# Attention and feed-forward on eight cores: later low parts, and W_o's chunks in fewer steps

**Profiler page.** How to read it: one execution, slowest core, us unless ns; L and a number is a source line. 1 busy time by engine, 2 the same in 40 slices (tenths; PEclk the granted TensorE clock), 3 DMA queues, 4 the chain that set the end, 5 groups by cost and what they waited for, 6 DMA issues and landing times. The chain is left out here.

```text
span 319.9 us, 5303 instructions; the slowest of 8 cores (315.5 to 319.9 us)
## 1 busy us (share of the span) xinstructions
PE 279.5 (87%) x1988; PEld 212.9 (67%) x1988; DVE 216.7 (68%) x334; ACT 134.3 (42%) x223; POOL 115.5 (36%) x109
## 2 busy tenths in 40 slices
PE   0899999929999999999979979989896949999980
PEld 0377677827777777777855666767674639999970
DVE  0697568657799899985465996898998154641115
ACT  2885571245320121345362644567562056333220
POOL 2389174766730088671001230311410012432223
PEclk9999999987999999999975977999999878999996
DMA  6926704574899224699594389999200000000001
GB/s 121 355 82 129 200 2 132 197 235 155 251 265 262 82 101 188 178 258 385 138 241 112 116 242 254 265 237 239 56 0 2 0 0 2 0 2 1 2 0 66
DMA packets 15001, 44.41 MB, mean 139 GB/s; under 512 B 1952, under 2 KB 2464, under 8 KB 13216
## 3 DMA queue, kind: packets, MB, share of 16 engines
q1 hardware_dynamic: 14976, 44.07, 49.1%
HBM read 29.38 MB, written 14.68 MB: 138 GB/s over the span
## 5 line engine op out<-in xcount | busy, mean ns | idle before, releaser
L949 DVE TENSOR_TENSOR at_acc<-at_probs,at_acc 128x960 f32<-128x960 f32 (+14 forms) x60 | 48.5, 809 | 4.0 <-ACT at_probs L925 0.2
L925 ACT ACTIVATE at_probs<-ps 128x1024 f32<-128x1024 f32 (+7 forms) x64 | 38.4, 624 | 26.5 <-PE ps L833 25.8
L655 DVE TENSOR_TENSOR pj_run_max<-ps,pj_run_max 128x960 f32<-128x960 f32 (+14 forms) x60 | 39.9, 689 | 6.9 <-PE ps L446 6.3
L399 PE MATMUL ps<-xt_hi,wk_hi 128*128 128x512 f32 x64 | 29.6, 462 | 6.3 <-issue 6.3
L330 POOL TENSOR_TENSOR pj_rotated<-pj_rotated,pj_turned 128x512 f32<-128x512 f32 (+1 forms) x20 | 23.5, 1175 | 30.1 <-DVE pj_turned L643 30.1
L399 PE MATMUL ps<-wv_hi,xt_hi 128*128 128x512 f32 x64 | 30.0, 468 | 0.7 <-DVE wv_lo L612 0.7
L794 POOL TENSOR_TENSOR at_w_abs<-at_w_abs,at_w_scale 128x512 f32<-128x512 f32 x4 | 5.7, 1417 | 66.1 <-DVE at_w_abs L957 66.1
L1220 DVE SCALAR_TENSOR_TENSOR v_all<-ps,s_gu,v_all 128x256 f32<-128x256 f32 x16 | 7.7, 484 | 31.7 <-PE ps L1123 30.1
L441 PE MATMUL ps<-pj_q_diag,pj_k_hi 128*128 128x256 f32 (+8 forms) x100 | 27.6, 343 | 0.9 <-DVE pj_run_max L655 0.6
L1099 POOL TENSOR_TENSOR ff_fuse_lo<-v_all,ff_fuse_hi 128x256 fp32r<-128x256 f32 x16 | 15.0, 937 | 37.0 <-ACT ff_fuse_hi L1175 37.0
L534 ACT ACTIVATE pj_k_hi<-pj_rotated 128x512 fp32r<-128x512 f32 x16 | 10.1, 634 | 43.3 <-POOL pj_rotated L330 43.3
(11 more groups left out here) (161 smaller groups left out, 665.6 us busy)
## 6 DMA issues: line engine op xcount, KB each, us to landing
parts<-pj_k_hi SPq DMA_DIRECT2D x32, 256.0 KB, 5.4
parts<-pj_k_lo SPq DMA_DIRECT2D x16, 256.0 KB, 6.0
xt_hi<-parts SPq DMA_DIRECT2D x5, 768.0 KB, 10.9
xt_lo<-parts SPq DMA_DIRECT2D x5, 768.0 KB, 13.0
v_all<-w_t SPq DMA_DIRECT2D x12, 256.0 KB, 8.5
x_raw<-x_t SPq DMA_DIRECT2D x6, 512.0 KB, 8.2
w_i<-w_ffn SPq DMA_DIRECT2D x4, 768.0 KB, 12.3
wk_hi<-parts SPq DMA_DIRECT2D x3, 768.0 KB, 11.3
```

Source lines behind the costliest of these rows:

```text
L399: last = nc.tensor.matmul(to, lhs, rhs, start=(k == 0 and n == 0), stop=(k == KC - 1 and n == 2))
L655: nc.vector.tensor_tensor(there, here, there, ALU.max).then_inc(max_taken, 1)
L925: nc.scalar.activation(to, here[:, :, :, seen(e)], ACT.Exp, scale=SCALE).then_inc(exp_done, 1)
L949: nc.vector.tensor_tensor(a, p, a, ALU.add).then_inc(added, 1)
```

**Old kernel.**

| what | value |
| --- | --- |
| median of 3 runs | 320.19 us (319.49 to 320.77) |
| profiled execution: its own time | 321.99 us |
| profiled execution: span of its slowest core (core 3) | 319.9 us |
| span of all cores | 315.5 to 319.9 us |
| mean granted TensorE clock of the cores | 0.937 to 0.944 of full speed |
| busy, share of the span | PE 87%, DVE 68%, ACT 42%, POOL 36% |
| POOL's additions for K0 units 1 to 3 start at | 58.27, 61.56, 64.81 us |
| POOL's subtractions for K0 units 0 to 2 start at | 57.02, 60.31, 63.59 us |
| VectorE's gap before the swaps of K1 units 0 to 3 | 0.84, 1.14, 0.84, 0.84 us |

**Reference program.**

```python
def _ternary_dequant(w):                      # for w_q, w_k, w_v, w_o
    wg = w.reshape(O, g, GROUP_SIZE)          # GROUP_SIZE 128
    scale = jnp.clip(jnp.mean(jnp.abs(wg), axis=-1, keepdims=True), EPS)
    wn = wg / scale
    q = jnp.where(wn > 0.5, 1.0, jnp.where(wn < -0.5, -1.0, 0.0))
    return (q * scale).reshape(O, I)

q, k, v = heads of x @ w.T                    # q and k then rotated (rope)
scores = jnp.einsum('bhqd,bhkd->bhqk', q, k) * scale       # causal mask
y = jnp.einsum('bhqk,bhkd->bhqd', softmax(scores), v)
x = _layernorm(x + y @ w_o.T)
x = _layernorm(x + _L0_ffn_ref(x, ...))       # silu(x Wg) * (x Wu), then Wd
```

**Change tried.** The low parts of the third tokens (X_LOADS entry 3) are made by VectorE during K1 and not during Q. POOL adds the two parts of a unit before it subtracts for the unit ahead of it. For W_o's chunks, the mean comes from the matmul itself (a matrix of 0.5/128 against magnitudes doubled by ScalarE); VectorE multiplies the sign by the mean and compares the magnitude with it, both straight from PSUM; POOL multiplies once and makes the low part, which VectorE made before; the high part is rounded seven tiles after SUM_AT's tile instead of four, the low part eight instead of five. TensorE waits for `signed` and `mask_done` where it waited for `scale_done`.

```diff
                 for product in PRODUCTS:                     # POOL, projections
                     u = TURN.get(product)
+                    if u is not None:
+                        add_parts(u)
                     if pending is not None:
                         low(pending)
-                    if u is not None:
-                        add_parts(u)
...
                     if before is not None:                   # VectorE, projections
                         swap_and_cosine(before)
-                        kind, _, g = PRODUCTS[r - 1]
-                        if kind == "q":
-                            low_tokens(3, g)
                     for m in units[:half]:
                         take_max(m)
                     if before is not None:
                         by_sine(before)
+                        for k in {("k", 1, 0): (0,), ("k", 1, 1): (1,), ("k", 1, 2): (2, 3)}.get(PRODUCTS[r - 1], ()):
+                            low_tokens(3, k)
...
 ABS_AT, SIGN_AT, QUANT_AT, HIGH_AT, LOW_AT = ({e + later: n for e, n in SUM_AT.items()}
-                                              for later in (-2, -1, 1, 4, 5))
+                                              for later in (-2, -1, 1, 7, 8))
...
                 def quantise(n):                             # POOL, attention
-                    quant = w_abs[:, n % 2, :]
+                    pool.wait_ge(signed, n + 1)
                     pool.wait_ge(mask_done, n + 1)
-                    nc.gpsimd.tensor_tensor(quant, quant, w_scale[:, n % 2, :], ALU.mult).then_inc(scaled, 1)
-                    pool.wait_ge(scaled, n + 1)
-                    pool.wait_ge(sign_done, n + 1)
-                    nc.gpsimd.tensor_tensor(quant, quant, w_sign[:, n % 2, :], ALU.mult).then_inc(quant_done, 1)
+                    nc.gpsimd.tensor_tensor(w_abs[:, n % 2, :], w_abs[:, n % 2, :], w_sign[:, n % 2, :],
+                                            ALU.mult).then_inc(quant_done, 1)
+
+                def low_weights(n):                          # was VectorE's
+                    pool.wait_ge(w_hi_done, n + 1)
+                    nc.gpsimd.tensor_tensor(wo_lo[:, n, :], w_abs[:, n % 2, :], wo_hi[:, n, :].bitcast(F32),
+                                            ALU.subtract).then_inc(w_lo_done, 1)
...
-                    nc.tensor.matmul(sum_bank(n), ones[:], w_abs[:, n % 2, :], start=True,
-                                     stop=True).then_inc(sum_ready, 1)
+                    nc.tensor.matmul(sum_bank(n), mean_of[:], w_abs[:, n % 2, :], start=True,
+                                     stop=True).then_inc(mean_ready, 1)
...
-                    nc.scalar.activation(w_abs[:, n % 2, :], w_raw[:, n, :], ACT.Abs).then_inc(abs_done, 1)
+                    nc.scalar.activation(w_abs[:, n % 2, :], w_raw[:, n, :], ACT.Abs, scale=2.0).then_inc(abs_done, 1)
...
                 def scale_and_mask(n):                       # VectorE, attention
-                    dve.wait_ge(sum_ready, n + 1)
-                    at_least(dve, scaled, n - 1)
-                    nc.vector.tensor_scalar(w_scale[:, n % 2, :], sum_bank(n), 1.0 / QGRP,
-                                            W_EPS, ALU.mult, ALU.max).then_inc(scale_done, 1)
-                    dve.wait_ge(scale_done, n + 1)
-                    nc.vector.scalar_tensor_tensor(w_abs[:, n % 2, :], w_abs[:, n % 2, :], 2.0, w_scale[:, n % 2, :],
-                                                   ALU.mult, ALU.is_gt).then_inc(mask_done, 1)
+                    dve.wait_ge(mean_ready, n + 1)
+                    dve.wait_ge(sign_done, n + 1)
+                    nc.vector.scalar_tensor_tensor(w_sign[:, n % 2, :], sum_bank(n), W_EPS, w_sign[:, n % 2, :],
+                                                   ALU.max, ALU.mult).then_inc(signed, 1)
+                    nc.vector.scalar_tensor_tensor(w_abs[:, n % 2, :], sum_bank(n), W_EPS, w_abs[:, n % 2, :],
+                                                   ALU.max, ALU.is_lt).then_inc(mask_done, 1)
```

More of the change, by code:

```diff
@@ L716, with attention_program @@
 ABS_AT, SIGN_AT, QUANT_AT, HIGH_AT, LOW_AT = ({e + later: n for e, n in SUM_AT.items()}
-                                              for later in (-2, -1, 1, 4, 5))
+                                              for later in (-2, -1, 1, 7, 8))
 CAST_AT = {(G - 1) * NJ + 7 + 2 * n: n for n in range(4)}
 TAIL_AT = {2 * n + 2: EARLY + n for n in range(NS - EARLY)}
-def attention_program(nc, parts, scales, s_down, w_ffn, x_own, v_all, tail_rows, mask, ident16, ones, k_slots,
+def attention_program(nc, parts, scales, s_down, w_ffn, x_own, v_all, tail_rows, mask, ident16, ones, mean_of, k_slots,
                       q_stack, wo_hi, wo_lo, y_hi, y_lo, w_i8, x_res, s_gu, s_dn, early, w_raw, ident, ps_all, k_loaded, q_loaded, wo_loaded, io_loaded):
@@ L741, in attention_program @@
         inv, y = sb("inv", [P, TQ], F32), sb("y", [P, 2, TQ], F32)
-        w_abs, w_scale, w_sign = (sb("w_" + n, [P, 2, C], F32) for n in ("abs", "scale", "sign"))
+        w_abs, w_sign = (sb("w_" + n, [P, 2, C], F32) for n in ("abs", "sign"))
         ps, ps_o = ps_all[:, 0:2 * S3, :], ps_all[:, 0:QT, :]
@@ L751, in attention_program @@
             sem("sums_ready"), sem("inverted"), sem("y_done"), sem("y_hi_done"), sem("y_lo_done"))
-        abs_done, sign_done, sum_ready, scale_done, mask_done = (
-            sem("abs_done"), sem("sign_done"), sem("sum_ready"), sem("scale_done"), sem("mask_done"))
-        scaled, quant_done, w_hi_done, w_lo_done = sem("scaled"), sem("quant_done"), sem("w_hi_done"), sem("w_lo_done")
+        abs_done, sign_done, mean_ready, signed, mask_done = (
+            sem("abs_done"), sem("sign_done"), sem("mean_ready"), sem("signed"), sem("mask_done"))
+        quant_done, w_hi_done, w_lo_done = sem("quant_done"), sem("w_hi_done"), sem("w_lo_done")
         def sum_group(n):
@@ L806, in _ @@
                         quantise(QUANT_AT[e])
+                    if e in LOW_AT:
+                        low_weights(LOW_AT[e])
                     g, i = divmod(e, NJ)
@@ L844, in values @@
                     if i == 0 and g:
-                        pe.wait_ge(scale_done, sum(v < e for v in SUM_AT))
+                        pe.wait_ge(signed, sum(v < e for v in SUM_AT))
+                        pe.wait_ge(mask_done, sum(v < e for v in SUM_AT))
                     for h in range(HG):
@@ L860, in sums, with mean_magnitudes @@
                     last.then_inc(sums_ready, 1)
-                def sum_magnitudes(n):
+                def mean_magnitudes(n):
                     pe.wait_ge(abs_done, n + 1)
-                    at_least(pe, scale_done, n)
+                    at_least(pe, signed, n)
+                    at_least(pe, mask_done, n)
                     at_least(pe, y_done, sum_group(n))
-                    nc.tensor.matmul(sum_bank(n), ones[:], w_abs[:, n % 2, :], start=True,
-                                     stop=True).then_inc(sum_ready, 1)
+                    nc.tensor.matmul(sum_bank(n), mean_of[:], w_abs[:, n % 2, :], start=True,
+                                     stop=True).then_inc(mean_ready, 1)
                 for e in range(LEAD):
@@ L876, in _ @@
                         if e in SUM_AT:
-                            sum_magnitudes(SUM_AT[e])
+                            mean_magnitudes(SUM_AT[e])
                     for e in range(pair, pair + LEAD):
@@ L992, in _ @@
                         nc.vector.tensor_copy(early[quarter][:, cols], w_i8[:, 0, quarter, :].bitcast(I8)[:, cols])
-                    if e in LOW_AT:
-                        low_weights(LOW_AT[e])
                     if e in SUM_AT:
@@ L1268, in build @@
         free += [q_stack[:, 2 * n:2 * n + 2].rearrange("p h g q -> p (h g q)") for n in range(2)]
-        attention_program(nc, parts, scales, s_down, w_ffn, x_own, v_all, tail_rows, mask, ident16, ones,
+        attention_program(nc, parts, scales, s_down, w_ffn, x_own, v_all, tail_rows, mask, ident16, ones, mean_of,
                           k_slots, q_stack, wv_hi, wv_lo, q_hi, q_lo, w_i8, x_res, s_gu, s_dn, early, x_raw, ident, ps, k_loaded, q_loaded,
```

**Effect.** Run time went down by 2.8%.

The changed kernel took 311.94 us (median of 4 runs, 309.44 to 322.46) against 320.48 us before, a ratio of 0.9718 with a 95% interval of 0.9681 to 0.9755; by that ratio 9.0 us less. (Every ratio here leaves out executions in which a die fell to a lower clock or that took over 1.5% longer than the kernel's fastest, as the one of 322.46 us with two cores at a mean clock of 0.872, so it can differ from the ratio of the medians.) The forecast was 309.0 us. The profiled execution took 309.44 us, its slowest core 307.5 us.

The account below looks back on a forecast made before the run. TensorE was taken as the bound, waiting for other engines before K1 and in attention. Terms of -7.6 and -5.2 us, plus about 0.5 for a late low part and a 1.1 discount, gave 309.0 us; range 304.8 to 314.5.

Parts of the forecast that it names:

- 1.1 us in all set aside for slow clock that comes back elsewhere: No place named: a discount of 1.1 us on the expected gain, for slow clock that returns elsewhere.
- The idle time before K1: Between Q and K1 products: about 5.0 us less TensorE idle time, plus 2.6 us from some 13 slow matmuls; 7.6 us.
- 2.55 were forecast: POOL adding while ScalarE rounds: a unit was to need about 2.55 us instead of 3.3.
- Most of it to last: Stages after K1: full of TensorE work, so most of the 7.6 us gained before them was expected to last.
- gaps of 0.8 to 1.1 us in K1: VectorE in K1: gaps of about 0.8 to 1.1 us per product, to hold the moved third-token low parts.
- Its rival, that the key stores and K3 would suffer: Late third low parts delay fourth tokens' load and key stores; K3 awaits rope table, attention keys: 323 us, slower 0.04.
- the 0.5 us for the last K3 low part: End of projections: the last K3 low part reaches memory later, costing about 0.5 us.
- W_o's rounding: Attention: one POOL multiplication and rounding three tiles later end ScalarE's 3.21 us wait; 1.8 us plus up to 3.4 of slow clock.
- VectorE's lighter W_o work itself buys little: Attention: VectorE's reduced work on W_o chunks was expected to gain little by itself; no separate size given.

**Why the prediction came near, and which of its steps failed.**

The kernel became 9.0 us faster, where 11.2 were forecast. The main causes are two, in two places. In the projections POOL adds a unit's parts before it subtracts for the unit ahead: with that order alone the kernel took 316.64 us (ratio 0.9891). In attention POOL multiplies once instead of twice for a W_o chunk: with that and the rounding where it was, 317.25 us (0.9905). In that edit VectorE also multiplies and compares straight from PSUM, and POOL makes the low part; the multiplication was not run without VectorE's share, so that it alone is the cause is argued and not shown.

The parts of the sum were each somewhat too high. Both edits of the projections without W_o's part brought 5.6 us by the ratio (314.72 us) where 7.1 were forecast, W_o's part alone 3.8 us where 5.2 were, with 1.1 us in all set aside for slow clock that comes back elsewhere.

**The idle time before K1: right in size, but its two edits are not worth the same.** The forecast took 7.6 us from the idle time and the slow matmuls after it, and Q and K1 together shrank from 25.17 to 17.64 us, by 7.5. It held that VectorE makes the low part of the third tokens ahead of the multiplication that frees the ring bank, and that this low part is late because POOL needs 3.3 us a unit. Both are so: either edit alone ends most of the 6.06 us of idle time, with 1.5 us left when only the low parts are moved and 1.8 when only POOL's order is changed (medians of eight cores). But moving only the low parts gave 319.93 us, no difference, because POOL's chain of adding, waiting for ScalarE and subtracting then showed one step later, in V2: TensorE waited 3.01 us there for the queries and V2 took 25.09 instead of 20.31 us. POOL's order alone took its unit from 3.29 to 2.52 us (2.55 were forecast), Q from 12.01 to 7.59 us and K1 to 11.00. The move adds the last microsecond or two (314.72 us with both): with POOL's order alone three of eight cores still lost their clock after some 2 us of idle time, with both none did.

**"Most of it to last": not quite.** V2 took 1.65 us longer (21.96 against 20.31), and no term of the sum held that. The last two low parts stand in front of V2's first maxima, take 2.93 us instead of about 1.3 because POOL works beside them, and TensorE waits 1.15 us for the maxima. With POOL's order alone, and the low parts where they were, V2 took 20.40 us. The forecast had seen gaps of 0.8 to 1.1 us in K1 but no limit behind it. Its rival, that the key stores and K3 would suffer, did not come: K2 with K3 took 35.44 us in both kernels. Nor did the 0.5 us for the last K3 low part: V3 took 23.87 against 23.88 us.

**W_o's rounding: one of its two remedies does nothing by itself.** The forecast put 5.2 us on ScalarE's wait, to be ended by one multiplication and by rounding later. Rounding later, by itself, ended ScalarE's wait and gained no time (322.05 us, ratio 1.0022): POOL's two multiplications, 3.2 us together, then fell on VectorE's low part, which took 1.76 us instead of 0.69, TensorE still stood for 1.4 us, and four of eight cores lost their clock afterwards. One multiplication without the later rounding cut the wait only from 3.21 to 2.00 us and gained 3.0 us. So it was not ScalarE's wait that held TensorE back, or not that alone: how long POOL works beside VectorE's sums counts for more than when ScalarE rounds. Whether the later rounding adds anything to the single multiplication stays open (ratios 0.9882 with it and 0.9905 without, whose intervals overlap).

**"VectorE's lighter W_o work itself buys little": it costs.** With everything of W_o's part but the low part left on VectorE the kernel took 313.78 us (ratio 0.9744 against 0.9882), better than W_o's part as the change has it; beside the projections' edits this was not run. On POOL the subtraction takes 1.79 us and the copy that starts a group takes 1.77 us beside it, against 0.69. The Trainium skill says, on the page "SBUF — State Buffer" in the section "Who interferes with whom", that a VectorE instruction with two inputs in SBUF contends with a POOL instruction that reads SBUF, and that when VectorE works in a two-port mode, as a copy can, whichever of the two issues first holds the shared ports for its whole instruction while the other waits. These rows agree: the copy begun 0.57 us after the subtraction ends 0.55 us after it.

**What came back.** Group 3 took 27.22 us against 26.22. At its end TensorE waits for VectorE's last sum before W_o's product, and its clock falls to 0.50 (core 3 of before, core 6 of the changed kernel):

```profile
245.94 0.64 PE L858 MATMUL ps<-at_acc,ones 128*32 128x256 f32 x8 [2.45 <-DVE at_acc L949]
```

```profile
232.65 1.08 PE L863 MATMUL ps<-at_acc,ones 128*32 128x256 f32 x8 [2.73 <-DVE at_acc L955]
```

The wait of 2.73 us comes with W_o's part: that part alone has it in all eight cores, with group 3 at 27.33 us, and the projections' edits alone have 2.45 us and 26.22. But the lost microsecond is mostly time at half clock and not the longer wait: two cores of the changed kernel waited 2.73 us as well and took 26.19 and 26.21 us. One of them (core 0) ran 3.45 us at half clock in group 3, core 2, which took 27.23 us, 6.85 us. Why the low clock lasts longer in six of the eight cores stays open. The 1.1 us set aside for such slow clock, with no place named, came near what groups 2 and 3 gave back, 1.3 us.

**What to carry to other kernels.**

When two engines hand a unit back and forth, let the middle one start the next unit before it finishes the last: here POOL's wait of 0.74 us in every unit cost 3.5 us by the ratio. A stall that moves is no gain; look at what waits behind the place that an operation is moved to, and try each edit alone, since one that takes a stall away from its row may only show it a stage later. Work taken off VectorE and given to POOL can cost VectorE more than it saves, when its own operations run beside it. And look at every core: an edit that makes the median core slower can still pay in the slowest, whose time counts.

**What the runs showed of the hardware.**

TensorE's clock after short idle times differs from core to core of one execution. With only POOL's order changed, two cores stood for 2.14 and 2.16 us before K1. In the first the granted clock was 0.50 from 66 to 68 us, which is 1.2 of the 2.4 GHz (K1 12.64 us); in the second it stayed at 1.00 (K1 10.96 us). In the run with only the rounding later, 1.42 us of idle time at the end of group 0 were followed by a granted clock of 0.50 in core 1, and 1.43 us by one of 1.00 in core 0. With only the low parts moved, three cores kept their clock even after 3.01 or 3.02 us before V2's maxima. So a wait of a microsecond or two is worth more than its own length only in some cores, and the time is that of the slowest.

POOL and VectorE lengthened each other's operations on tiles in SBUF, the one that began second above all: VectorE's subtraction of 512 columns took 0.68 or 0.69 us alone and 1.76 begun beside POOL's multiplication, its copy of 1024 columns 0.69 and 1.77 beside POOL's subtraction; POOL's subtraction took 1.27 us where nothing of VectorE's ran when it began (one multiplication with the earlier rounding, core 2) and 1.79 just behind one of VectorE's sums. In the first case VectorE's sum of 384 columns, begun right behind it, took 1.65 us, where one of 448 columns takes 0.63. VectorE's multiplications from PSUM and POOL's additions beside them in K0 kept their 0.68 and 1.29 us.
